# Two attention layers on eight cores: order of v, load form of h, source of k and engine of the table splits changed

## The edit

v's units 0 and 1 are computed between the q and k projections and the position products, in the two accumulator banks; the position products use the other six banks. For the first two projection units the four products with the high part of x go first. h is stored with one row of 1024 numbers for each key row, variant and head, and loaded in eight transfers, two for each variant; TensorE waits for a variant only when it comes to it. k is loaded from SBUF for all pairs, and the k store is gone. The second half of the h store waits for the first pair's rows. w is placed ahead of q. The tables and v's weights are split on GpSimd; the exp table is loaded ahead of the projections' splits; the last split of k comes behind the position products; the products for the bias fold move from the first pair to the end of the prologue.

```diff
 def h_loads(p):
 
-    return 2 * 2 * (p // 2 + 1)
+    return 2 * ((p + 1) // 2)
...
-def prologue_bank(t, j):
-
-    return t.banks[j % len(t.banks)]
+REL_BANKS = (0, 1, 2, 3, 6, 7)
 
 
 def rel_bank(t, u):
 
-    return prologue_bank(t, QK_UNITS + u)[:, 0:LINES * LINE]
+    return t.banks[REL_BANKS[u % len(REL_BANKS)]][:, 0:LINES * LINE]
 
 
 def v_bank(t, u):
 
-    return prologue_bank(t, QK_UNITS + REL_UNITS + u)[:, 0:2 * C]
+    return t.acc[u % 2][:, 0:2 * C]
...
     def place_k(p, i):
+        slot, first = (0, QPART * p) if p < 2 else (1, QPART * (p - 2))
         for part, at in ((0, 0), (1, HD), (0, Q_LAST)):
-            if p < 2:
-                source = (t.k_hi, t.k_lo)[part][0][QPART * p:QPART * (p + 1), :]
-            else:
-                source = scratch["k"][QPART * (p - 2):QPART * (p - 1), part]
-            sp.dma_start(t.k[i][at:at + HD].bitcast(F32), source).then_inc(S.keys[i], 16)
+            sp.dma_start(t.k[i][at:at + HD].bitcast(F32), (t.k_hi, t.k_lo)[part][slot][first:first + QPART, :]).then_inc(S.keys[i], 16)
 
     def place_h(p, i):
-        for part in range(2):
-            for b in range(2):
-                rows = t.q[i][MAIN + KROWS * part:MAIN + KROWS * (part + 1)].rearrange("p v e (g b n) -> p (v e g) b n", g=COLBLOCKS, b=2)
-                sp.dma_start(rows[:, :, b].bitcast(F32), scratch["h"][part, p - 1, b]).then_inc(S.h_rows[i], 16)
+        for v in range(VARIANTS):
+            for part in range(2):
+                source = scratch["h"][part, :, p - 1].rearrange("(r v e) n -> v r e n", v=VARIANTS, e=2)[v]
+                sp.dma_start(t.q[i][MAIN + KROWS * part:MAIN + KROWS * (part + 1), v].bitcast(F32), source).then_inc(S.h_rows[i][v], 16)
...
+    place_first_h(sp, t, S, 0)
+    sp.wait_ge(S.rel_lo, TABLE_UNITS)
+    place_first_h(sp, t, S, 1)
     sp.wait_ge(S.rel_hi, REL_UNITS)
     place_w(0, 0)
+    sp.wait_ge(S.rows[0], 16 * rows_loads(0))
     place_w(1, 1)
-    sp.wait_ge(S.h_rows[0], 16 * h_loads(0))
-    sp.wait_ge(S.h_lo_row, 64)
+    sp.wait_ge(S.h_first, 16 * 8)
     sp.wait_ge(S.h_stored, 64)
     place_h(1, 1)
 
     for p in range(PAIRS):
         if 1 <= p < PAIRS - 1:
             sp.wait_ge(S.s_done, 2 * KTILES * p)
+            place_w(p + 1, (p + 1) % 2)
             place_q(p + 1, (p + 1) % 2)
-            place_w(p + 1, (p + 1) % 2)
-            sp.wait_ge(S.k_stored, 16)
+            if p == 1:
+                sp.wait_ge(S.qk_lo, QK_SPLITS)
             place_k(p + 1, (p + 1) % 2)
             place_h(p + 1, (p + 1) % 2)
...
-    pool.wait_ge(S.rel_lo, TABLE_UNITS)
-    place_first_h(pool, t, 1, S.h_lo_row)
-    pool.wait_ge(S.qk_lo, QK_SPLITS)
-    pool.dma_start(scratch["k"], t.late[:, 1:QUADS]).then_inc(S.k_stored, 16)
     for part in range(2):
+        if part == 0:
+            pool.wait_ge(S.rel_hi, TABLE_UNITS)
+        else:
+            pool.wait_ge(S.rows[0], 16 * rows_loads(0))
         for b in range(2):
-            dst = scratch["h"][part, :, b].rearrange("u k n -> k u n")
-            pool.dma_start(dst, t.h_parts[part][b::2, 1:PAIRS].bitcast(F32)).then_inc(S.h_stored, 16)
+            dst = scratch["h"][part].rearrange("k u (g b n) -> k (u g) b n", g=COLBLOCKS, b=2)[:, :, b]
+            src = t.h_parts[part][b::2, 1:PAIRS].rearrange("p u (g n) -> p (u g) n", g=COLBLOCKS)
+            pool.dma_start(dst, src.bitcast(F32)).then_inc(S.h_stored, 16)
...
     PRODUCTS = [(0, 0, 0), (0, 1, 0), (1, 0, 0), (1, 1, 0), (0, 0, 1), (1, 0, 1)]
     pe.wait_ge(W.w_hi_set, 1)
-    for u in range(QK_UNITS):
+    order = [(u, m) for ms in (range(4), range(4, 6)) for u in range(NHALF) for m in ms]
+    order += [(u, m) for u in range(NHALF, QK_UNITS) for m in range(len(PRODUCTS))]
+    for i, (u, m) in enumerate(order):
         tile, n = divmod(u, NHALF)
-        for m, (c, w_part, x_part) in enumerate(PRODUCTS):
-            if u == 0 and m == 1:
-                pe.wait_ge(W.w_split, 1)
-            if u == 0 and x_part == 0 and w_part == 0:
-                pe.wait_ge((S.x_hi0, S.x_hi1)[c], 1)
-            if u < NHALF and x_part == 1:
-                pe.wait_ge(S.x_lo, NC2 * u + c + 1)
-            last = nc.tensor.matmul(t.banks[u], (t.w_hi, t.w_lo)[w_part][:, c, bass.ts(tile, 128)],
-                                    (t.x_hi, t.x_lo)[x_part][:, c, half(n)], start=(m == 0), stop=(m == len(PRODUCTS) - 1))
-        last.then_inc(S.qk_done, 1)
+        c, w_part, x_part = PRODUCTS[m]
+        if i == 1:
+            pe.wait_ge(W.w_split, 1)
+        if u == 0 and x_part == 0 and w_part == 0:
+            pe.wait_ge((S.x_hi0, S.x_hi1)[c], 1)
+        if u < NHALF and x_part == 1:
+            pe.wait_ge(S.x_lo, NC2 * u + c + 1)
+        last = nc.tensor.matmul(t.banks[u], (t.w_hi, t.w_lo)[w_part][:, c, bass.ts(tile, 128)],
+                                (t.x_hi, t.x_lo)[x_part][:, c, half(n)], start=(m == 0), stop=(m == len(PRODUCTS) - 1))
+        if m == len(PRODUCTS) - 1:
+            last.then_inc(S.qk_done, 1)
+
+    def value_unit(u):
+        if u >= 2:
+            pe.wait_ge(S.rel_lo, REL_UNITS - len(REL_BANKS) + u - 1)
+        for s in range(2):
+            for m, (c, w_part, x_part) in enumerate(PRODUCTS):
+                last = nc.tensor.matmul(v_bank(t, u)[:, C * s:C * (s + 1)], (t.x_hi, t.x_lo)[x_part][:, c, bass.ts(2 * u + s, 128)],
+                                        t.wv[:, w_part, c, :], start=(m == 0), stop=(m == len(PRODUCTS) - 1))
+        last.then_inc(S.v_done, 1)
+
+    pe.wait_ge(W.wv_set, 2)
+    value_unit(0)
+    value_unit(1)
...
-        if 4 <= u < 6:
+        if 2 <= u < 4:
             pe.wait_ge(S.qk_lo, Q_SPLITS + 1)
-        elif 6 <= u < len(t.banks):
-            pe.wait_ge(S.qk_lo, QK_SPLITS)
-        elif u >= len(t.banks):
-            pe.wait_ge(S.rel_lo, u - len(t.banks) + 1)
+        elif 4 <= u < 6:
+            pe.wait_ge(S.v_taken, u - 3)
+        elif u >= 6:
+            pe.wait_ge(S.rel_lo, u - len(REL_BANKS) + 1)
...
-    pe.wait_ge(W.wv_set, 2)
-    for u in range(V_UNITS):
-        pe.wait_ge(S.rel_lo, TABLE_UNITS + u + 1)
-        for s in range(2):
-            for m, (c, w_part, x_part) in enumerate(PRODUCTS):
-                last = nc.tensor.matmul(v_bank(t, u)[:, C * s:C * (s + 1)], (t.x_hi, t.x_lo)[x_part][:, c, bass.ts(2 * u + s, 128)],
-                                        t.wv[:, w_part, c, :], start=(m == 0), stop=(m == len(PRODUCTS) - 1))
-        last.then_inc(S.v_done, 1)
-
+    value_unit(2)
+    value_unit(3)
+    if "fold" in hooks:
+        pe.wait_ge(S.v_taken, V_UNITS)
+        hooks["fold"]()
...
+                if p:
+                    pe.wait_ge(S.h_rows[p % 2][s // COLBLOCKS], 16 * h_loads(p))
             if m >= S_RING:
                 pe.wait_ge(S.exp_done, m - S_RING + 1)
+            elif m == 1:
+                pe.wait_ge(S.qk_lo, QK_SPLITS)
             elif m == S_RING - 1:
                 pe.wait_ge(S.v_taken, V_UNITS)
             score_unit(p, e, s, score_buffer(t, m), True)
...
+    nc.scalar.activation(t.warm[:], t.eps[:], ACT.Exp)
+    def split(i):
         src, high, _ = split_places(t, i)
         act.wait_ge(S.qk_done, units_of_split(i))
         nc.scalar.activation(high, src, ACT.Identity, bias=split_bias(t, i)).then_inc(S.qk_hi, 1)
+
+    def take_v(u):
+        act.wait_ge(S.v_done, u + 1)
+        bank = v_bank(t, u).rearrange("p (s i e r) -> p s i e r", s=2, e=2, r=HD)
+        for e in range(2):
+            dst = t.v[:].rearrange("p i s r -> p s i r")[:, 2 * u:2 * u + 2, :, 2 * HD * e:2 * HD * e + HD]
+            last = nc.scalar.activation(dst, bank[:, :, :, e], ACT.Copy)
+        last.then_inc(S.v_taken, 1)
+
+    for i in range(QK_SPLITS - 1):
+        split(i)
+    act.wait_ge(G.ones_set, 1)
+    for u in range(2):
+        take_v(u)
...
-    act.wait_ge(G.ones_set, 1)
-    for u in range(V_UNITS):
-        act.wait_ge(S.v_done, u + 1)
-        bank = v_bank(t, u).rearrange("p (s i e r) -> p s i e r", s=2, e=2, r=HD)
-        for e in range(2):
-            dst = t.v[:].rearrange("p (i e) s r -> p s i e r", e=2)[:, 2 * u:2 * u + 2, :, e, HD * e:HD * (e + 1)]
-            last = nc.scalar.activation(dst, bank[:, :, :, e], ACT.Copy)
-        last.then_inc(S.v_taken, 1)
-
-    nc.scalar.activation(t.warm[:], t.eps[:], ACT.Exp)
+    split(QK_SPLITS - 1)
+    for u in range(2, V_UNITS):
+        take_v(u)
...
+    for i in range(QK_SPLITS - 1):
+        split(i)
     for u in range(REL_UNITS):
         src, high, low = rel_places(t, u)
         dve.wait_ge(S.rel_hi, u + 1)
         nc.vector.tensor_tensor(low, src, high.bitcast(F32), ALU.subtract).then_inc(S.rel_lo, 1)
+    split(QK_SPLITS - 1)
 
...
+        if p in (0, FULL_PAIRS):
+            dve.wait_ge(S.keys[1], 16 * keys_loads(p + 1))
...
+        set_tables(nc.gpsimd, t, W[0], G)
+        pool.wait_ge(W[0].w_loaded, weight_loads(io[0]))
+        split_value_weights(nc.gpsimd, t, W[0])
         store_layer(nc, pool, t, S[0], scratch)
```

(103 more changed lines are left out.)

2 lines of the change are left out of this document (removed).

## The program it belongs to

```python
x = x + conv0(groupnorm(x))          # x: (8, 32, 32, 192), 32 groups
x = x + conv1(groupnorm(x))          # second layer: weights with LoRA adapters of rank 4

def conv(x, qkv_w, qkv_b, proj_w, proj_b, rel_pos_h, rel_pos_w):   # 12 heads of 16
    q, k, v = split(x.reshape(b, n, 192) @ qkv_w + qkv_b)           # n = 1024 positions
    attn = einsum('bqc,bkc->bqk', q * SCALE, k)
    rel_h = einsum('bhwc,hkc->bhwk', q_on_grid, Rh)                 # Rh[i, j] = rel_pos_h[i - j + 31]
    rel_w = einsum('bhwc,wkc->bhwk', q_on_grid, Rw)
    attn = softmax(attn + rel_h[..., :, None] + rel_w[..., None, :])
    return (attn @ v) @ proj_w + proj_b
```

## Baseline

| | |
|---|---|
| time, median of 3 | 374.08 us (372.88 to 374.14) |
| profiled execution | 374.43 us, span of its slowest core 372.6 us |
| busy: TensorE, ScalarE, VectorE, GpSimd | 88%, 64%, 58%, 10% |
| DMA queue of SyncE | 15360 packets, 24.15 MB, 46.9% of 16 engines |
| chain that ended last | TensorE 56%, DMA 20%, VectorE 10% |
| one step of a pair (of eight) in the chain | scores 1.12 us, value products 0.99 us |
| issue of one h transfer (L440) in the chain | 0.65 to 0.69 us |
| granted TensorE clock, 29.0 to 53.5 us; 75.0 to 93.0 us | 0.50; 1.00 of full speed |

### Its profile

One profiled execution on the slowest core, in us unless ns is written; L12 is line 12 of the kernel. 1 busy time (PEld: TensorE's weight loads), 2 busy tenths in 40 slices (PEclk: granted clock), 3 DMA queues, 4 the chain that ended last, 5 costly groups with the idle time before them and its releaser, 6 DMA issues.

```text
span 372.6 us, 4317 instructions; the slowest of 8 cores (362.2 to 372.6 us)
## 1 busy us (share of the span) xinstructions
PE 326.1 (88%) x1627; PEld 177.2 (48%) x1627; DVE 217.4 (58%) x307; ACT 238.9 (64%) x285; POOL 37.1 (10%) x49
## 2 busy tenths in 40 slices
PE   2878999999899959899899699999879897979980
PEld 1658983544333424334488599434333333323440
DVE  2888424063994809493954960807639392929280
ACT  1185439597598948796215651899849796958720
POOL 7260605000000000000003250000000000000000
PEclk9995558899899989999858655699989999989995
DMA  7245895395958697200001779539695969620011
GB/s 175 47 72 98 202 348 107 34 136 60 131 65 113 76 105 82 26 2 0 1 3 29 110 128 375 117 32 142 71 114 63 119 75 116 76 20 1 2 35 57
DMA packets 17884, 33.20 MB, mean 89 GB/s; under 512 B 3224, under 2 KB 9688, under 8 KB 17600
## 3 DMA queue, kind: packets, MB, share of 16 engines
q1 hardware_dynamic: 15360, 24.15, 46.9%
q0 software_dynamic: 2384, 8.63, 7.2%
q10 hardware_dynamic: 112, 0.07, 0.1%
HBM read 11.09 MB, written 8.13 MB: 52 GB/s over the span
## 4 chain that ended last, share of the span: by engine, by line
PE 56%; DMA 20%; DVE 10%; SPq 7%; ACT 3%; issue 2%; ACTq 0%
PE scores L579 20%; DMA q<-scratch_h 18%; PE acc L590 16%; PE scores L563 5%; DVE q_parts L837 4%; PE scores L572 3%; PE acc L572 3%; DMA qk_bias<-in_L_qk_bias 2%; PE scores L503 2%; SPq L440 2%; PE acc L563 2%; DVE inverses L868 2%; SPq L434 2%; DVE late L878 2%; PE scores L535 1%
## 5 line engine op out<-in xcount | busy, mean ns | idle before, releaser
L734 ACT ACTIVATE probs_ring<-scores 128x1024 f32<-128x1024 f32 x192 | 185.8, 1021 | 47.0 <-PE scores L579 47.0
L579 PE MATMUL scores<-q,k 128*128 128x512 f32 x384 | 121.7, 441 | 17.6 <-DMA q<-scratch_h 17.0
L579 PEld LDWEIGHTS scores<-q,k 128*128 128x128 f32 x384 | 68.7, 199 | 110.1 <-issue 55.5
L590 PE MATMUL acc<-probs_ring,v 128*32 128x512 f32 x768 | 106.8, 629 | 1.2 <-ACT probs_ring L734 1.2
L853 DVE CAST q<-q 112x2048 fp32r<-112x2048 f32 x36 | 41.9, 1220 | 19.4 <-DMA q<-split 9.4
L866 DVE LOAD_MASK_SELECT sums<-acc x28 | 0.2, 9 | 83.1 <-PE acc L590 83.1
L868 DVE RECIPROCAL inverses<-sums 128x512 f32<-128x512 f32 (+1 forms) x14 | 40.5, 2896 | 0.5
L878 DVE TENSOR_TENSOR late<-acc,inverses 32x512 f32<-32x512 f32 (+3 forms) x56 | 34.2, 611 | 1.8
L590 PEld LDWEIGHTS acc<-probs_ring,v 128*32 128x32 f32 x768 | 15.4, 110 | 38.5 <-issue 33.0
L486 POOL CAST q_parts<-q_parts 32x1024 fp32r<-32x1024 f32 x12 | 12.4, 1033 | 149.5 <-ACT q_parts L704 148.6
L563 PE MATMUL scores<-q_parts,tables 96*128 96x192 f32 x96 | 21.2, 399 | 0.0
(11 more groups left out here) (91 smaller groups left out, 220.7 us busy)
## 6 DMA issues: line engine op xcount, KB each, us to landing
q<-split SPq DMA_DIRECT2D x24, 256.0 KB, 7.7
scratch_h<-q POOLq DMA_DIRECT2D x8, 640.0 KB, 11.6
q<-scratch_h SPq DMA_DIRECT2D x40, 128.0 KB
q<-q_parts SPq DMA_DIRECT2D x12, 256.0 KB, 4.7
k<-scratch_k SPq DMA_DIRECT2D x24, 128.0 KB, 8.3
scratch_k<-late POOLq DMA_DIRECT2D x2, 1024.0 KB, 8.3
q<-q_parts SPq DMA_DIRECT2D x12, 128.0 KB, 5.3
k<-late SPq DMA_DIRECT2D x12, 128.0 KB, 4.1
```

The source lines that it names most:

```text
L579: last = nc.tensor.matmul(dst[:, half(n)], t.k[p % 2][:, e, bass.ts(KEY_TILES[s], 128)], t.q[p % 2][:, KEY_TILES[s] % VARIANTS, e, half(n) ...
L590: last = nc.tensor.matmul(t.acc[p % 2][VW * m:VW * (m + 1), :], t.v[:, 2 * p + e, KEY_TILES[s], :], probs[:, e, half(n)], start=(s == 0), ...
L734: nc.scalar.activation(t.probs[n % P_RING][:, e, :], score_buffer(t, m)[:], ACT.Exp, bias=-SHIFT).then_inc(S.exp_done, 1)
```

## On the chip

Faster: a run takes 6.5% less time than it did.

The changed kernel took 349.93 us (median of 4 runs, 349.16 to 350.19), the kernel before 374.11 us in the same comparison; the ratio is 0.935 (95% interval 0.931 to 0.939), 24.2 us less. That is inside the forecast range, 2.9 us above the forecast 347 us.

A forecast was written before the change was run, and what follows sets the result against it. TensorE sets the attention pace but waits 17.0 us for h, as later pairs' loads outlast about 17 us of work. Gains of 17, 7, 2, 1.5 and 1 sum to minus 28.5, against 2 us for new waits: 347 us, 339 to 357.

The forecast's parts named there:

- Eight waits for h, 17.0 us, would vanish: At later pairs' starts, TensorE's eight waits for h rows, 17.0 us in all, would all go: minus 17 us.
- A load below the 17 us of a pair: In the attention pairs, loading a later pair would take below 17 us, about eight steps of TensorE work.
- Long pieces in place of short ones as the reason: In a pair's load, h in long rows instead of many short pieces would shorten it; part of the minus 17 us.
- Waiting by variant: At a pair's start only h's first variant has to be there; part of the minus 17 us.
- k from SBUF in place of HBM: In a pair's load, k no longer coming from HBM would shorten it; part of the minus 17 us.
- 7 us from the prologues: Before each layer's scores, half of v moved and width rows less crowded by stores: 3.5 us a layer, minus 7.
- 1 us from high products first and splits on GpSimd: In the projections, hi products first and v's weights split on GpSimd bring the first q part forward: minus 1 us.
- 3.5 us from exp table and fold: Exp table (1.28 us) leaves the path in both layers, minus 2; bias fold (1.89 us) moves into a wait, minus 1.5.
- 2 us for new waits: Set against the gains: six banks instead of eight, and K's last split behind the position products, cost 2 us.
- The rival: In pair loads, eight h issues instead of four make each load 3 us longer, all waited for: 383 us; slower 0.04.

## Afterwards

### Why the prediction was right on the time and wrong in part of its mechanism

**Main cause.** The gain comes from how the h rows of a pair are loaded. Their high parts go to one group of eight partitions and their low parts to another. Before, four transfers of 128 KB in 1 KB pieces filled first one group and then the other, at 62 GB/s with the DMA engines busy 58% of the time; the load of a pair took 22.0 us, a pair 17 us, and TensorE waited 15.2 us in all (mean of eight cores) for h. After, eight transfers of 64 KB in 4 KB pieces alternate between the groups at 74 to 86 GB/s, and scores start with the first variant. That edit alone in the kernel before gave 353.2 us in place of 373.8, which is 20.6 of the 24.2 us. Of its parts: with all eight transfers waited for, the changed kernel took 356.4 us; with their order alone turned back to one group after the other, 380.0 us; with a single transfer over all sixteen partitions, 349.4 us. Alternating wasn't enough by itself: in the kernel before, with its 128 KB transfers and 1 KB pieces, it gave 370.8 us against 374.6 and a rate of 62 to 64 GB/s. Whether the smaller transfers or the longer pieces make the alternation work is open.

**Eight waits for h, 17.0 us, would vanish: right, and worth more than counted.** No core waits for h any more. The two layers' pairs, up to the last value product, became 26.5 us shorter (means: 120.2 to 106.8 and 117.6 to 104.5 us), not 17. The profiled core's 17.0 us is 15.2 us as a mean; the remaining 11 us have two sources. The fold and the exp table left the first pair of layer 0 (3.1 us, below). The other 8 us are mostly slow products behind the waits, which the prediction did not count. With the form of h alone changed, the pairs were 23.2 us shorter for 15.2 us of waits, and TensorE's score and value products in them took some 7.5 us less, though they are the same products. In the pairs with waits the granted clock was 0.90 (93 to 110 us) and 0.91 (130 to 148 us) of 2.4 GHz, after the change it was 1.00 from 73 to 158 us. One group of four score products took 2.05 us behind a wait in place of 1.19.

**A load below the 17 us of a pair: wrong.** With the eight alternating transfers all waited for, one load on the profiled core took 19.9 us from its first issue to its last landing, 2 us less than one in the kernel before, and 5.3 to 6.5 us of waits for h came back on each core. In the changed kernel TensorE doesn't need the last rows at the start of a pair, and the waits are gone.

**Long pieces in place of short ones as the reason: not enough, and not shown to be needed.** It was the first of the prediction's three reasons. With 4 KB pieces in two transfers, one per group, the changed kernel took 380.0 us, and with four transfers of 1 KB pieces 387.9 us: 8 us apart, where the eight alternating transfers of 4 KB pieces, all waited for as well, gave 356.4 us. The windows of the run with two long transfers show the old rate, 63 GB/s. The traces show a share of 0.53 to 0.58 for transfers to eight partitions and 1.03 to 1.05 for sixteen. By the Trainium skill, page "DMA: Bandwidth & Descriptors", section "Why a DMA increments its semaphore by 16 and not by 1", a transfer issued by SyncE runs on the largest number of engines up to 16 that divides the slowest dimension (of size over 1) of both sides: eight for eight partitions, and always the same lowest ones. The trace agrees with half of the engines for eight partitions and all for sixteen. By the Trainium skill, page "SBUF — State Buffer", section "Door 1: The DMA port swizzle (why `[64,N]` ≈ `[32,N]`)", four neighbouring partitions share a port, counted at 27.2 GB/s, so each group of eight reaches two ports; an estimate from that page is 54 GB/s for one group and 109 GB/s for both. The measured 61 to 63 and 117 to 119 GB/s lie 8 to 16% above these, and the measurement decides. No run here varied the port alone.

**Waiting by variant: right in kind.** With all four variants waited for, the kernel took 356.4 us, so it is worth 6.5 us. With the single transfer over sixteen partitions it isn't needed: 349.4 us without it.

**k from SBUF in place of HBM: worth nothing that can be measured.** With k stored to HBM and loaded from it again the kernel took 349.7 us.

**7 us from the prologues (half of v moved, width rows less crowded): wrong, it was 0.** The move did what it was meant to, TensorE's idle time in front of the position products fell from 3.67 to 0.73 us. But scores need the width rows (the position terms of w), and these landed 9.2 us after their issue on the profiled core. From the end of the position products to the first scores of layer 0 it took 10.5 us before, filled with v, and 10.9 us after, 5.8 of it idle on the profiled core. The prediction had the right constraint, that the width rows end the wait, and a landing time that was too short. The kernel before already showed it: on its core 0 the same rows had landed 9.9 us after their issue, when the scores started, 0.8 us after the end of v. So v filled a gap that the rows had set. One part of the 9 us is the first half of the h store: held back as well, it lets scores begin 1.7 and 1.3 us earlier, at 348.7 us. A second may be the queue: the change also moved the low half of the first pair's h rows from GpSimd's queue to SyncE's, where eight such transfers are now issued ahead of the width rows (38.83 to 46.21 us) and four were before (36.81 to 39.52 us). No run put these back alone, and the rest stays open.

**1 us from high products first and splits on GpSimd: wrong sign.** The first projection product started 1.0 us later (16.3 against 15.3 us, means). On the profiled core, beside GpSimd's splits (11.1 to 15.05 us), VectorE's centring of x took 2.44 us for two in place of 1.41, and two variance steps 1.02 in place of 0.35. The Trainium skill's page "SBUF — State Buffer", section "Who interferes with whom", has VectorE and GpSimd compete for one pair of ports, whole instructions at a time; the trace agrees with that in kind. No run moved the splits back alone.

**3.5 us from exp table and fold: about right, for another split.** The first pair of layer 0 took 17.8 us in place of 20.9 with the form of h alone changed, 3.1 us less. Only layer 0 had the table load in its chain, so 2 us for both layers was too much. The fold cost more than its 1.89 us: behind it on the profiled core, eight value products took 1.80 us and four score products 1.91 us, where 0.99 and 1.12 are usual. Against the gains the prediction set 2 us for new waits; the first prologue lost 1.6 us, 1.0 us of it ahead of the first projection product.

**The rival (eight transfers in place of four make each load 3 us longer) fell.** Eight alternating transfers, all waited for, gave 356.4 us, two with the same bytes and pieces 380.0 us. An issue took 0.3 us (median of the 80 on the profiled core) and not the 0.7 us of before. The rival's 383 us had also been added up wrong: it counted 15 us gained elsewhere, where the other terms come to 9.5 us (7, 2, 1.5 and 1, less 2), which gives 388.6 us.

The sum came out near by luck, because two errors cancelled. In means of eight cores it was 15.2 us for the waits and 8 us for products that no longer run slow behind a wait, 3.1 us for exp table and fold, less 1.6 us in the first prologue and 1.1 us at the ends of the layers: 23.6 us, of the 23.7 us by which the cores' mean span fell. The forecast had 17, 0, 3.5 and, for the prologues, 8 less 2.

### What to carry to other kernels

When a load has to fit into a compute stretch, look at the DMA share and rate in the window where it runs alone. Here a share near a half with a low rate meant that each transfer reached too few partitions, and one transfer over sixteen partitions in place of eight (62 to 118 GB/s) helped where longer pieces alone did little. Where the partitions can't be joined, try small transfers that alternate between the groups (here 64 KB in 4 KB pieces; with 128 KB in 1 KB pieces no clear gain showed). Work moved off TensorE's queue brings nothing where a transfer ends the wait, so look up when that transfer lands before counting on the gap.

### What was not expected of the hardware

- The order of two loops around eight equal transfers changed the kernel by 23.6 us (380.0 against 356.4 us).
- A wait of up to 4 us can cost more than its length: the granted clock of its stretch was 0.90 and 0.91 in two pairs of the kernel before.
- In front of layer 1's projections the clock differs by core. In the changed kernel, cores 0, 3, 5 and 7 were granted 0.66 from 170 to 190 us and began the projections at 183.8 to 185.3 us, the other four 1.00 and 178.4 to 179.2 us. The slowest four cores of the kernel are those with the lower clock. Why the clock falls on some and not on others wasn't tested.
